# A running sum shared between VectorE and GpSimd in the second pass of a two-pass attention

## The chip, the cores and the metric

The kernel runs on one core of a Trainium2 chip, as one launch. The metric is device time in microseconds (µs), the median of several executions. The engines are TensorE (PE, matrix products into PSUM), VectorE (DVE), ScalarE (ACT), GpSimd (POOL) and SyncE (SP, which issues transfers). Each runs its own instruction list in order and waits for the others by counting semaphores.

## The reference, cut to what matters

The reference runs two transformer-like layers on 128 query rows of width 512. The part that matters is the cross attention of the second layer: 128 queries against 12,544 context rows, 16 heads of 32 numbers each, float32.

```python
B, N, M, D = (2, 1024, 128, 512)
NUM_HEADS = 16
...
return {..., 'wq': ..., 'bq': ..., 'wkv': jax.random.normal(ks[4], (2 * D, D), jnp.float32) * w_std, 'bkv': ..., 'wp': ..., 'bp': ...}
```

Keys and values are the context rows times `wkv` plus a bias; the scores of a head are its queries times its keys, scaled by the root of 1/32; softmax over all 12,544 keys; the weights times the values, divided by the sum of the weights, give the head's output. Around this stand another sparse cross attention, a small self attention with a state-space block, a ternary feed-forward layer, a latent attention and a mixture of 32 experts, all on the same 128 rows.

## The kernel before, in words

Everything is written out by hand: one block of code per engine, in program order, with explicit waits. The second layer's cross attention has two passes over the context, which is cut into 25 blocks of 512 rows (the last has 256).

- First pass, per block: keys and values are projected and written out to DRAM, and the largest score of each query and head is found (`tensor_reduce` at L1376 on VectorE). GpSimd splits the context into an upper and a lower half (L409). GpSimd's code has no more work after that until the small inverse roots of the later norms (`inverse_root`, L386).
- Second pass, in 98 tiles of 128 keys (`NT`, counted by `T`). For each tile:
  - `turned_scores(T)` on TensorE makes the scores with keys on the partitions: four products that put minus the maximum into the banks (L696), then 16 products of keys and queries (L701). It waits for the first half of tile T-1's exponentials, because six PSUM banks are used in turn, four per tile.
  - `weights(T)` on ScalarE takes the exponential in two halves (L1011) into `p_T[T % 2]`, a tile of 128 by 4 by 512 numbers (4 groups of heads), of which there are two. From T = 2 on it waits until tile T-2 is no longer needed: by TensorE (`pv_done`) and by the running sum (`added`).
  - `weigh(T)` on TensorE multiplies the weights with the values (L713), after both halves of the exponential.
  - VectorE adds the tile to the running sum `p_sum` (128 by 2048 numbers; L1391 copies for T = 0, L1394 adds for the other 97).
- Behind the last tile TensorE sums `p_sum` over its partitions (L754, the step `den4`), and VectorE divides (L1397, L1398).

TensorE's code goes in the order scores of T+1, values of T. Keys and values come back from DRAM in blocks of four tiles, on SP's queue, two blocks in flight. All of `p_T` and `p_sum` lies in one large tensor, which the trace calls `big`.

Of the kernel before, what the change touches and what calls it, by code (L numbers as in the profile page):

```python
# [21 lines left out]
ALU = mybir.AluOpType  # L22
# [29 lines left out]
NT = LK // P  # L52
# [71 lines left out]
def build(nc, A, out):  # L124
    with ExitStack() as st:
# [3 lines left out]
        def sem(name):  # L129
            return st.enter_context(nc.semaphore(name))  # L130
# [39 lines left out]
        def R(off, *shape, rows=P):  # L170
            n = 1
            for s in shape:
                n *= s
            v = big[0:rows, off:off + n]
            if len(shape) == 1:
                return v
            names = "abcd"[:len(shape)]
            return v.rearrange(f"p ({' '.join(names)}) -> p {' '.join(names)}",
                               **dict(zip(names, shape)))
# [8 lines left out]
        p_T = [R(o, 4, 512) for o in L1X_T["p"]]  # L188
        p_sum = R(L1X_T["sum"], 4, 512)
# [31 lines left out]
        exp_done = sem("weights_done")  # L221
        pv_done = sem("values_summed")
        added = sem("weights_added")

        first_q = [8 * b for b in range(BLOCKS)]
        PROJECTED = first_q[-1] + 4 + TILES[-1]
# [140 lines left out]
        @block.gpsimd  # L367
        def _(pool):
            nc.gpsimd.memset(mhalf[:, :], -0.5).then_inc(consts_set, 1)
            pool.wait_ge(consts_set, 2)  # L370
            pool.wait_ge(*dve_s["idx"])
            g = R(L0X_T["g"], WIN, D)
            g2 = R(L0X_T["g2"], WIN, P)
            for j in range(WIN):
                pool.indirect_dma_start(out=g[:, j, :], out_offset=None, in_=A["ctx"],
                                        in_offset=bass.IndirectOffsetOnAxis(ap=idx[:, j:j + 1], axis=0)
                                        ).then_inc(gathered, 16)
            for j in range(WIN):
                pool.indirect_dma_start(out=g2[:, j, :], out_offset=None, in_=A["ropek"],
                                        in_offset=bass.IndirectOffsetOnAxis(ap=idx[:, j:j + 1], axis=0)  # L380
                                        ).then_inc(gathered2, 16)

            def inverse_root(n, c, k=1):

                pool.wait_ge(var_ready, n + 1)
                nc.gpsimd.tensor_tensor(rstd[:, c:c + k], var[:, c:c + k], mhalf[:, 0:k], ALU.pow).then_inc(rstd_ready, 1)  # L386

            inverse_root(0, 0)
            inverse_root(1, 1)
            inverse_root(2, 2)  # L390
            t = L0A_T
            ud, Bb = R(t["ud"], DC, P), R(t["Bb"], NS, P)

            for c in range(DC):
                if c == 0:
                    pool.wait_ge(*dve_s["ud2"])
                    pool.wait_ge(*dve_s["Bb2"])
                    pool.wait_ge(*act_s["Bb2"])
                if c >= 2:
                    pool.wait_ge(*dve_s[f"hc{c - 2}"])  # L400
                nc.gpsimd.tensor_tensor(R(t["dB"] + (c % 2) * 2048, NS, P),
                                        ud[:, c, :].unsqueeze(1).broadcast_to([P, NS, P]), Bb,
                                        ALU.mult).then_inc(*pool_s.done(f"dB{c}"))
            inverse_root(3, 3)
            inverse_root(4, 4)
            for b in range(BLOCKS):
                n = KEYS[b]
                pool.wait_ge(ctx_upper, b + 1)
                nc.gpsimd.tensor_tensor(ctx_l[b % 2][:, :, 0:n], ctx_raw[b % 2][:, :, 0:n],  # L409
                                        ctx_h[b % 2][:, :, 0:n].bitcast(F32), ALU.subtract).then_inc(ctx_split, 1)  # L410
            inverse_root(5, 5)
            inverse_root(6, 6, 2)
            inverse_root(7, 8)
# [3 lines left out]
        def _(pe):  # L417
# [287 lines left out]
            def weigh(T):  # L705
                b, kt = T // 4, T % 4
                if kt == 0:
                    pe.wait_ge(v_back[b % 2], 16 * (b // 2 + 1))
                pe.wait_ge(exp_done, 2 * T + 2)
                for g in range(4):  # L710
                    for j in range(4):
                        h = 4 * g + j
                        m = mm(pk[32 * j:32 * j + 32, 6, g * P:(g + 1) * P], v_old[b % 2][:, kt, 32 * h:32 * h + 32],  # L713
                           p_T[T % 2][:, j, g * P:(g + 1) * P], start=(T == 0 and g == 0), stop=(T == NT - 1),
                           skip_group_check=True)
                m.then_inc(pv_done, 1)
# [31 lines left out]
            for T in range(NT):  # L748
                if T + 1 < NT:
                    turned_scores(T + 1)  # L750
                weigh(T)
            pe.wait_ge(added, NT)
            for j in range(4):
                m = mm(pk[32 * j:32 * j + 32, 7, :], ones[:, 0:32], p_sum[:, j, :], start=True, stop=True)  # L754
            m.then_inc(*pe_s.done("den4"))
# [131 lines left out]
        def _(act):  # L887
# [116 lines left out]
            def weights(T):  # L1004
                act.wait_ge(st_done, T + 1)
                if T >= 2:
                    act.wait_ge(pv_done, T - 1)
                    act.wait_ge(added, T - 1)
                for half in range(2):
                    b0 = (4 * T + 2 * half) % 6  # L1010
                    nc.scalar.activation(p_T[T % 2][:, 2 * half:2 * half + 2, :], pk[:, b0:b0 + 2, :], ACT.Exp,  # L1011
                                         scale=scale).then_inc(exp_done, 1)
# [10 lines left out]
            for T in range(NT):  # L1023
                weights(T)
# [44 lines left out]
        def _(dve):  # L1069
            V = nc.vector  # L1070
# [317 lines left out]
            for T in range(NT):  # L1388
                dve.wait_ge(exp_done, 2 * T + 2)
                if T == 0:  # L1390
                    V.tensor_copy(p_sum, p_T[T % 2]).then_inc(added, 1)  # L1391
                else:
                    dve.wait_ge(added, T)
                    V.tensor_tensor(p_sum, p_sum, p_T[T % 2], ALU.add).then_inc(added, 1)  # L1394
            dve.wait_ge(pv_done, NT)
            dve.wait_ge(*pe_s["den4"])
            link(V.reciprocal(R(t["rec"], 512), pk[:, 7, :]))  # L1397
# [247 lines left out]
```

## Time and profile before

| what | µs |
|---|---|
| median of 3 executions (1665.52 to 1672.31) | 1671.12 |
| the profiled execution, its own time | 1671.58 |
| its span, from the first to the last instruction | 1669.8 |
| TensorE busy | 1421.8 |
| VectorE busy | 769.2 |
| ScalarE busy | 486.3 |
| GpSimd busy | 170.8 |
| the second pass, from the first exponential to the end of the last sum | 1099.19 to 1362.98 |

Busy time is the sum over the instructions of an engine. The time outside the span is 1.8 µs. A timeline row gives the start, the duration, the engine, the line and the shapes; instructions that repeat are merged (x32), and the bracket behind is the idle time of the engine before it and whom it waited for.

### The profile page before, as it was taken

Reading aid. Unit: us, or ns where it says so; the run is one execution under the profiler, and the core shown is the slowest. Engines: PE = TensorE matmul, PEld = TensorE weight load, DVE = VectorE, ACT = ScalarE, POOL = GpSimd, SP = SyncE. Lnnn points to the kernel's source line nnn. Section 1 sums busy time; section 2 is a strip of 40 time slices with the busy share of each in tenths; the row PEclk is TensorE's granted clock in tenths of the full one; section 3 lists DMA queues with packets and bytes.
Section 4 is the critical chain, followed back from the end, with each engine's and each line's share of the span. In section 5 each row is a group of like instructions: output and inputs, shape, how many; then the busy total and the mean of one; then the engine's idle time right before and its main releaser. Section 6 shows DMA issues by size and latency. Waiting matters only on the chain.

```text
span 1669.8 us, 26979 instructions
## 1 busy us (share of the span) xinstructions
PE 1421.8 (85%) x12206; PEld 1029.6 (62%) x12206; DVE 769.2 (46%) x564; ACT 486.3 (29%) x663; POOL 170.8 (10%) x64
## 2 busy tenths in 40 slices
PE   1868643577999999999999999879989977689999
PEld 1765532555767777677776777667777756554444
DVE  0433789967133333333333333468888872430000
ACT  0110164411222222222222222147777740111111
POOL 4000004402112121211212121000000000000000
PEclk9959766778999999999999999979999988799999
DMA  9405400031232424242333323295555515317785
GB/s 297 163 1 226 187 0 0 0 130 60 76 124 103 146 82 151 76 151 101 127 115 112 132 95 114 95 363 201 201 204 186 195 65 235 152 39 261 288 288 199
DMA packets 44828, 239.69 MB, mean 144 GB/s; under 512 B 4256, under 2 KB 6304, under 8 KB 25200
## 3 DMA queue, kind: packets, MB, share of 16 engines
q1 hardware_dynamic: 43712, 235.09, 38.2%
q0 software_dynamic: 1008, 2.95, 0.5%
q8 instruction: 93, 1.52, 0.4%
q14 instruction: 15, 0.12, 0.0%
HBM read 186.38 MB, written 51.64 MB: 143 GB/s over the span
## 4 chain that ended last, share of the span: by engine, by line
PE 71%; DVE 12%; issue 7%; ACT 6%; POOL 2%; DMA 1%; SPq 0%; DVEq 0%; POOLq 0%
PE pk L674 17%; PE pk L663 16%; PE pk L834 7%; PE pk L685 6%; PE pk L701 6%; ACT big L1011 6%; DVE big L1298 4%; PE pk L434 4%; PE pk L851 3%; PE pk L696 3%; PE pk L442 3%; PE pk L421 2%; PE pk L713 1%; DVE big L1376 1%; DMA big<-in_kbv 1%
## 5 line engine op out<-in xcount | busy, mean ns | idle before, releaser
L1376 DVE TENSOR_REDUCE big<-pk 128x4 f32<-128x2048 f32 (+1 forms) x100 | 224.9, 2249 | 424.1 <-PE pk L685 424.1
L889 ACT ACTIVATE big<-pk 128x512 f32<-128x512 f32 (+3 forms) x156 | 87.8, 571 | 541.7 <-PE pk L674 321.3
L1394 DVE TENSOR_TENSOR big<-big 128x2048 f32<-128x2048 f32 x97 | 222.3, 2292 | 38.2 <-ACT big L1011 38.0
L1011 ACT ACTIVATE big<-pk 128x1024 f32<-128x1024 f32 x196 | 190.1, 1023 | 91.3 <-PE pk L701 91.3
L996 ACT ACTIVATE big<-pk,cols 128x512 f32<-128x512 f32 (+1 forms) x100 | 67.9, 679 | 183.1 <-PE pk L663 183.1
L685 PE MATMUL pk<-big 32*128 32x512 f32 (+1 forms) x800 | 114.4, 642 | 7.7 <-DVE big L1376 7.7
L834 PE MATMUL pk<-big,xT 128*128 128x512 f32 x256 | 114.9, 592 | 0.0
L701 PEld LDWEIGHTS pk<-big 32*128 32x128 f32 x3136 | 109.2, 191 | 5.5 <-issue 2.1
L713 PE MATMUL pk<-big 128*32 128x128 f32 x3136 | 109.3, 279 | 3.4 <-issue 2.4
L701 PE MATMUL pk<-big 32*128 32x128 f32 x3136 | 108.6, 274 | 1.7 <-issue 1.6
L624 PE MATMUL pk<-big,cst 128*128 128x128 f32 x256 | 45.5, 360 | 69.6 <-DVE big L1302 69.6
L713 PEld LDWEIGHTS pk<-big 128*32 128x32 f32 x3136 | 81.4, 111 | 16.8 <-issue 3.8
L624 PEld LDWEIGHTS pk<-big,cst 128*128 128x128 f32 x256 | 44.0, 272 | 71.2 <-DVE big L1302 71.2
L663 PE MATMUL pk<-ctx_h_a,wkv_h 128*128 128x512 f32 (+1 forms) x208 | 80.2, 386 | 8.8 <-POOL ctx_l_a L409 8.8
L409 POOL TENSOR_TENSOR ctx_l_a<-big,ctx_h_a 128x2048 fp32r<-128x2048 f32 (+1 forms) x13 | 57.3, 4409 | 280.2 <-ACT ctx_h_a L986 280.2
L834 PEld LDWEIGHTS pk<-big,xT 128*128 128x128 f32 x256 | 48.5, 190 | 60.3 <-issue 60.3
L674 PE MATMUL pk<-wkv_h,ctx_h_a 128*128 128x512 f32 x200 | 83.2, 416 | 0.0
L1535 DVE SCALAR_TENSOR_TENSOR big<-pk,big 128x256 f32<-128x256 f32 x32 | 15.4, 484 | 145.9 <-ACT big L1049 145.8
L409 POOL TENSOR_TENSOR ctx_l_b<-big,ctx_h_b 128x2048 fp32r<-128x2048 f32 x12 | 55.2, 4600 | 245.8 <-ACT ctx_h_b L986 245.8
L674 PE MATMUL pk<-wkv_h,ctx_h_b 128*128 128x512 f32 x192 | 80.3, 418 | 0.0
L663 PE MATMUL pk<-ctx_h_a,wkv_l 128*128 128x512 f32 (+1 forms) x208 | 79.9, 384 | 0.0
L663 PE MATMUL pk<-ctx_l_a,wkv_h 128*128 128x512 f32 (+1 forms) x208 | 79.9, 384 | 0.0
(283 smaller groups left out, 2247.4 us busy)
## 6 DMA issues: line engine op xcount, KB each, us to landing
big<-in_moe SPq DMA_DIRECT2D x32, 1024.0 KB, 5.7
big<-in_ctxT SPq DMA_DIRECT2D x24, 1024.0 KB, 7.1
k_spill<-big SPq DMA_DIRECT2D x24, 1024.0 KB, 3.8
v_spill<-big SPq DMA_DIRECT2D x24, 1024.0 KB, 4.8
big<-k_spill SPq DMA_DIRECT2D x24, 1024.0 KB, 4.9
big<-v_spill SPq DMA_DIRECT2D x24, 1024.0 KB, 6.1
big<-in_moe SPq DMA_DIRECT2D x32, 512.0 KB, 3.7
big<-in_w SPq DMA_DIRECT2D x3, 2816.0 KB, 18.8
```

Of the source, the lines that this page charges most:

```text
L409: nc.gpsimd.tensor_tensor(ctx_l[b % 2][:, :, 0:n], ctx_raw[b % 2][:, :, 0:n], ctx_h[b % 2][:, :, 0:n].bitcast(F32), ALU.subtract).then_inc ...
L624: m = mm(pk[:, c // 4, (c % 4) * P:(c % 4 + 1) * P], ident, hc[:, s, :], start=(s == 0), stop=(s == NS - 1))
L663: m = mm(pk[:, 4 + i % 4, 0:n], a[:, c, gs], x[b % 2][:, c, 0:n], start=(c == 0 and j == 0), stop=(c == KC - 1 and j == 2))
L674: m = mm(pk[:, 4 + i % 4, :], x[b % 2][:, c, ks], a[:, c, D:2 * D], start=(c == 0 and j == 0), stop=(c == KC - 1 and j == 2))
L685: m = mm(pk[:, j, 0:n], qT[r, g, :], k_new[b % 2][r, g, 0:n], start=True, stop=True)
L701: m = mm(pk[:, (4 * T + j) % 6, g * P:(g + 1) * P], k_old[b % 2][r, g, kt * P:(kt + 1) * P], qT[r, g, :], start=False, stop=(g == 3), skip ...
L713: m = mm(pk[32 * j:32 * j + 32, 6, g * P:(g + 1) * P], v_old[b % 2][:, kt, 32 * h:32 * h + 32], p_T[T % 2][:, j, g * P:(g + 1) * P], start ...
L834: m = mm(pk[:, b, :], xT[:, c, :], slot[:, c, :], start=(c == 0), stop=(c == KC - 1))
L889: return nc.scalar.activation(dst, src, ACT.Copy)
L1011: nc.scalar.activation(p_T[T % 2][:, 2 * half:2 * half + 2, :], pk[:, b0:b0 + 2, :], ACT.Exp, scale=scale).then_inc(exp_done, 1)
L1376: V.tensor_reduce(peak[:, b, 4 * g:4 * g + 4], pk[:, 0:4, 0:KEYS[b]], AX, ALU.max).then_inc(max_done, 1)
L1394: V.tensor_tensor(p_sum, p_sum, p_T[T % 2], ALU.add).then_inc(added, 1)
```

## The change

GpSimd takes the last of the four head groups of the running sum (the last 512 of 2048 numbers per partition), VectorE keeps the first three. GpSimd gets a semaphore of its own, `added_last`, for which ScalarE (before it writes a buffer again) and TensorE (before `den4`) now wait too.

```diff
@@ gpsimd
                                         ctx_h[b % 2][:, :, 0:n].bitcast(F32), ALU.subtract).then_inc(ctx_split, 1)
+            for T in range(NT):
+                pool.wait_ge(exp_done, 2 * T + 2)
+                if T == 0:
+                    nc.gpsimd.tensor_copy(p_sum[:, 3, :], p_T[T % 2][:, 3, :]).then_inc(added_last, 1)
+                else:
+                    pool.wait_ge(added_last, T)
+                    nc.gpsimd.tensor_tensor(p_sum[:, 3, :], p_sum[:, 3, :], p_T[T % 2][:, 3, :], ALU.add).then_inc(added_last, 1)
             inverse_root(5, 5)
@@ tensor
             pe.wait_ge(added, NT)
+            pe.wait_ge(added_last, NT)
@@ scalar
                     act.wait_ge(added, T - 1)
+                    act.wait_ge(added_last, T - 1)
@@ vector
                 if T == 0:
-                    V.tensor_copy(p_sum, p_T[T % 2]).then_inc(added, 1)
+                    V.tensor_copy(p_sum[:, 0:3, :], p_T[T % 2][:, 0:3, :]).then_inc(added, 1)
                 else:
                     dve.wait_ge(added, T)
-                    V.tensor_tensor(p_sum, p_sum, p_T[T % 2], ALU.add).then_inc(added, 1)
+                    V.tensor_tensor(p_sum[:, 0:3, :], p_sum[:, 0:3, :], p_T[T % 2][:, 0:3, :], ALU.add).then_inc(added, 1)
```

GpSimd's list at the end of the first pass, as it was before (the `ctx_l` rows are the last splits of the context, `rstd` are inverse roots of later norms; the brackets hold the semaphores waited for):

```order
L409 TENSOR_TENSOR ctx_l_a<-big,ctx_h_a 128x2048 [waits ctx_upper_written]
L409 TENSOR_TENSOR ctx_l_b<-big,ctx_h_b 128x2048 [waits ctx_upper_written]
L409 TENSOR_TENSOR ctx_l_a<-big,ctx_h_a 128x4x256 [waits ctx_upper_written]
L386 TENSOR_TENSOR rstd<-var,mhalf 128x1 [waits var_ready]
L386 TENSOR_TENSOR rstd<-var,mhalf 128x2 [waits var_ready]
L386 TENSOR_TENSOR rstd<-var,mhalf 128x1 [waits var_ready]
```

The same place with the change (its lines are numbered one to ten higher):

```order
L410 TENSOR_TENSOR ctx_l_a<-big,ctx_h_a 128x2048 [waits ctx_upper_written]
L410 TENSOR_TENSOR ctx_l_b<-big,ctx_h_b 128x2048 [waits ctx_upper_written]
L410 TENSOR_TENSOR ctx_l_a<-big,ctx_h_a 128x4x256 [waits ctx_upper_written]
L415 COPY big<-big 128x512 [waits weights_done]
L418 TENSOR_TENSOR big<-big 128x512 [waits weights_of_last_heads_added,weights_done] x97
L387 TENSOR_TENSOR rstd<-var,mhalf 128x1 [waits var_ready]
L387 TENSOR_TENSOR rstd<-var,mhalf 128x2 [waits var_ready]
L387 TENSOR_TENSOR rstd<-var,mhalf 128x1 [waits var_ready]
```

One copy and 97 additions now stand between the last split and the first of the late inverse roots.

VectorE's list at the second pass, before (the cast of `neg_max_rows` is the last step ahead of the pass, the reciprocal the first behind it):

```order
L1387 CAST neg_max_rows<-pk 128x512 [waits pe_steps,dve_steps]
L1391 COPY big<-big 128x2048 [waits weights_done,dve_steps]
L1394 TENSOR_TENSOR big<-big 128x2048 [waits weights_added,weights_done] x97
L1397 RECIPROCAL big<-pk 128x512 [waits pe_steps,values_summed]
L1398 TENSOR_TENSOR big<-pk,big 128x512 [waits dve_chain]
```

And with the change:

```order
L1397 CAST neg_max_rows<-pk 128x512 [waits pe_steps,dve_steps]
L1401 COPY big<-big 128x1536 [waits weights_done,dve_steps]
L1404 TENSOR_TENSOR big<-big 128x1536 [waits weights_added,weights_done] x97
L1407 RECIPROCAL big<-pk 128x512 [waits pe_steps,values_summed]
L1408 TENSOR_TENSOR big<-pk,big 128x512 [waits dve_chain]
```

The count and the waits stay, and each instruction has 1536 numbers per partition for 2048.

## Rows read from the trace of the kernel before

**Rows 1.** The page, busiest groups: line, engine, shapes, count | busy, mean ns | idle before, releaser.

```profile
L1394 DVE TENSOR_TENSOR big<-big 128x2048 f32<-128x2048 f32 x97 | 222.3, 2292 | 38.2 <-ACT big L1011 38.0
L1011 ACT ACTIVATE big<-pk 128x1024 f32<-128x1024 f32 x196 | 190.1, 1023 | 91.3 <-PE pk L701 91.3
```

**Rows 2.** Windows, 100 µs of the second pass: busy and count per engine, clock, DMA.

```profile
1200.00:1300.00 100.00, 92.07 (x2544) 76.06 (x2540) 85.10 (x39) 72.22 (x75) 0.00 (x0) 0.98 0.56 197
```

**Rows 3.** Timeline of all engines, one tile of the second pass.

```profile
1135.08 1.94 ACT L1011 ACTIVATE big<-pk 128x1024 f32<-128x1024 f32 x2 [0.61 <-PE pk L701]
...
1136.16 0.50 PE L696 MATMUL pk<-neg_max_rows,ones_r 32*128 32x512 f32 x4
...
1136.50 1.05 PE L701 MATMUL pk<-big 32*128 32x128 f32 x32
1137.05 2.29 DVE L1394 TENSOR_TENSOR big<-big 128x2048 f32<-128x2048 f32 x1 [0.26 <-ACT big L1011]
...
1137.48 1.08 PE L713 MATMUL pk<-big 128*32 128x128 f32 x32
1137.64 1.94 ACT L1011 ACTIVATE big<-pk 128x1024 f32<-128x1024 f32 x2 [0.62 <-PE pk L701]
```

**Rows 4.** Timeline of ScalarE, tiles of the second pass with long waits.

```profile
1159.15 1.94 ACT L1011 ACTIVATE big<-pk 128x1024 f32<-128x1024 f32 x2 [1.48 <-PE pk L701]
...
1252.95 1.94 ACT L1011 ACTIVATE big<-pk 128x1024 f32<-128x1024 f32 x2 [2.75 <-PE pk L701]
...
1256.81 1.94 ACT L1011 ACTIVATE big<-pk 128x1024 f32<-128x1024 f32 x2 [1.92 <-PE pk L701]
...
1319.78 1.94 ACT L1011 ACTIVATE big<-pk 128x1024 f32<-128x1024 f32 x2 [1.76 <-PE pk L701]
```

**Rows 5.** Timeline of GpSimd, the last split product of the state-space block.

```profile
324.68 4.55 POOL L401 TENSOR_TENSOR big<-big 128x2048 f32<-128x2048 f32 x1 [6.68 <-DVE big L1302]
```

**Rows 6.** Timeline of VectorE, the last two scans of the state-space block.

```profile
324.79 8.72 DVE L1298 TENSOR_TENSOR_SCAN big<-big 128x2048 f32<-128x2048 f32 x1
...
336.02 4.42 DVE L1298 TENSOR_TENSOR_SCAN big<-big 128x2048 f32<-128x2048 f32 x1
```

**Rows 7.** Timeline of GpSimd, the first two splits of the context.

```profile
407.65 4.49 POOL L409 TENSOR_TENSOR ctx_l_a<-big,ctx_h_a 128x2048 fp32r<-128x2048 f32 x1
412.10 4.75 POOL L409 TENSOR_TENSOR ctx_l_b<-big,ctx_h_b 128x2048 fp32r<-128x2048 f32 x1
```

**Rows 8.** Timeline of VectorE, the same scaling of a norm at two places.

```profile
362.40 0.55 DVE L1095 TENSOR_SCALAR xn<-xres,sc,rstd 128x512 f32<-128x512 f32 x1 [0.66 <-POOL rstd L386]
...
407.71 4.71 DVE L1095 TENSOR_SCALAR xn<-xres,sc,rstd 128x512 f32<-128x512 f32 x1 [0.66 <-POOL rstd L386]
```

**Rows 9.** Timeline of VectorE, an operation on two tensors of 1024 numbers.

```profile
234.93 1.22 DVE L1278 TENSOR_TENSOR big<-big 128x1024 f32<-128x1024 f32 x1
```

**Rows 10.** GpSimd's groups by line and shape: count | busy, mean ns | idle before, releaser.

```profile
L409 POOL TENSOR_TENSOR ctx_l_a<-big,ctx_h_a 128x2048 fp32r<-128x2048 f32 x12 | 54.9, 4579 | 258.7 <-ACT ctx_h_a L986 258.7
...
L409 POOL TENSOR_TENSOR ctx_l_a<-big,ctx_h_a 128x1024 fp32r<-128x1024 f32 x1 | 2.4, 2370 | 21.5 <-ACT ctx_h_a L986 21.5
```

**Rows 11.** Timeline, the sum of the third tile, and the end of the pass.

```profile
1108.62 2.29 DVE L1394 TENSOR_TENSOR big<-big 128x2048 f32<-128x2048 f32 x1 [1.50 <-ACT big L1011]
...
1360.69 2.29 DVE L1394 TENSOR_TENSOR big<-big 128x2048 f32<-128x2048 f32 x1 [0.26 <-ACT big L1011]
...
1363.04 1.06 PE L754 MATMUL pk<-big,ones 128*32 128x512 f32 x8 [1.25 <-DVE big L1394]
```

**Rows 12.** Windows of 5 µs: the pass's start and its longest gap, columns as in rows 2.

```profile
1100.00:1105.00 5.00, 4.73 (x72) 3.94 (x76) 1.40 (x2) 3.07 (x4) 0.00 (x0) 0.50 1.02 431
...
1250.00:1255.00 5.00, 3.38 (x64) 2.52 (x60) 2.37 (x2) 2.15 (x3) 0.00 (x0) 0.77 0.59 213
```

**Rows 13.** Timeline of ScalarE, the second and the third tile of the pass.

```profile
1102.86 1.94 ACT L1011 ACTIVATE big<-pk 128x1024 f32<-128x1024 f32 x2 [1.72 <-PE pk L701]
1106.65 1.94 ACT L1011 ACTIVATE big<-pk 128x1024 f32<-128x1024 f32 x2 [1.85 <-PE pk L701]
```

More of the change, by code:

```diff
@@ L223, in build @@
         added = sem("weights_added")
+        added_last = sem("weights_of_last_heads_added")
         first_q = [8 * b for b in range(BLOCKS)]
```

## The prediction

> **What bounds the kernel now.** The change touches the second pass alone, so I read that stage and not the page's shares. The page's groups come first: VectorE adds 97 times at 2292 ns, and ScalarE's 196 halves take 1023 ns each [rows 1]. In a window of 100 µs of the pass TensorE is busy for 92, VectorE for 85, ScalarE for 72, GpSimd for nothing [rows 2]. VectorE looks close to the bound, but a share does not say which wait ends last.
>
> The timeline of one tile does [rows 3]. ScalarE starts a tile at 1135.08 and the next at 1137.64: 2.56 µs. Follow that step back. At 1137.64 ScalarE starts, having waited for the scores (L701), which ended at 1136.50 + 1.05 = 1137.55. The score products began at 1136.16, just behind the first half of the exponential (1135.08 + 1.02 = 1136.10). So the loop is half an exponential, then the scores, then the next exponential. The sum is not in it: VectorE starts at 1137.05, ends at 1139.34, and ScalarE needs it only before it writes that buffer again, at the tile behind the next one (about 1140.2). VectorE then idles 0.26 µs before its next sum. Over all 97 sums that idle time is 38.2 µs, and its releaser is ScalarE; ScalarE's own idle time before its halves, 91.3 µs, is all put down to the scores and none to the sum [rows 1].
>
> Some tiles take longer because the scores come late. ScalarE's idle time, 0.61 or a little more as a rule, is 1.48, 2.75, 1.92 and 1.76 in [rows 4]; two more are of the first one's kind (1.18 and 1.50).
>
> **What the change does, part by part.**
>
> *VectorE's sum gets shorter.* 2048 numbers take 2.29 [rows 1] and 1024 take 1.22 [rows 9], so 512 cost 0.535 and 1536 cost 1.755. That is 0.535 less, 97 times 0.535 = 52 µs of busy time, all of it off the loop. Only behind the last tile does TensorE wait for the sum itself (end 1362.98, L754 at 1363.04 [rows 11]). Alone, this edit is worth 0.5 µs.
>
> *GpSimd gets 98 short instructions.* 2048 numbers take it 4.58 and 1024 take 2.37 [rows 10]: 1.10 per 512, so an addition of 512 takes about 1.26. GpSimd has no other work here, and 1.26 fits into 2.56 if it runs beside VectorE's 1.755. The inverse roots queued behind it are needed after the pass only. ScalarE's added wait is one semaphore more for an instruction that has three; the start follows the scores by 0.09 with those three, so I cost it at nothing; its bound, were it another 0.09, is 96 × 0.09 = 9 µs, with no row for it.
>
> *But do the two run beside each other?* Both wait for the same exponential, so they start together every time. The trace has places where both work on SBUF. A scan on VectorE, which reads two tensors as the sum does, takes 4.42 alone; started 0.11 behind a GpSimd product it takes 8.72 [rows 6]. The product ends at 324.68 + 4.55 = 329.23 [rows 5], the scan at 333.51, 4.28 later: it stood until GpSimd was done, with only 0.14 of its 4.42 hidden. Six more scans behind such a product take 8.64 to 8.73. The scaling of a norm takes 0.55 alone and 4.71 when it starts 0.06 behind GpSimd [rows 7, 8]. The other direction has one row: GpSimd's second split starts at 412.10, while that scaling runs to 412.42, and ends at 416.85, in 4.75 for its usual 4.58 [rows 7, 8, 10]. It ends 4.43 behind VectorE's end, with 0.15 of its own time hidden. The two take turns.
>
> No row has a plain two-tensor addition of VectorE against GpSimd. The nearest is the scan, and I take it. The Trainium skill states this as a rule that speaks against the change (SBUF — State Buffer, section Who interferes with whom): a VectorE instruction with two SBUF inputs contends with a GpSimd instruction that reads SBUF, and the one that comes second blocks for the whole of the first. The scans agree (8.72 for 4.42). In the section on the bandwidth-pool intuition the same page gives some 115 ns from VectorE's end to the blocked side's going on; by it, as an estimate, the pair below would be 0.1 longer and the whole some 10 µs more, which the split's 4.43 does not show.
>
> *The price of a pair.* VectorE's turn, counted from GpSimd's end, is 1.755 - 0.14 = 1.62. GpSimd's turn, counted from VectorE's end, is 1.26 - 0.15 = 1.11, and 1.10 straight from the slope; I take 1.10. One pair takes 2.72. That is more than the loop's 2.56, so from the third tile on the pair sets the pace: ScalarE's buffer comes free only when both parts of tile T-2 are added. The other end is a pair with nothing hidden, 1.755 + 1.26 = 3.02; the low end is no contention. I take 2.72 since both turns have a row that measures just such a hand-over.
>
> *The late tiles.* With the pair as the pace, ScalarE has slack. It starts 0.09 behind GpSimd's end, is done 1.94 later, so a sum could start at 2.06 where the pair is free only at 2.72: 0.66. The scores are ready at 0.09 + 1.02 + 0.06 + 1.39 + 0.09 = 2.65, against 2.72 + 0.09: 0.16. A gap up to about 0.8 is swallowed, and the slack is back some six tiles later. Of the six gaps, in excess of the usual 0.64, 0.84, 0.54, 0.86 and 1.12 leave about 0.4 together, and the double one, 2.11 + 1.28, leaves 2.6: about 3.0 µs remain of 6.7.
>
> *The sum.* The first two tiles keep their length, as TensorE's clock is at 0.50 there and they take 3.67 and 3.79 [rows 12, 13]. The third tile's sum starts at 1108.62 [rows 11]. From there 96 pairs: 96 × 2.72 = 261.1, plus 3.0, gives 1372.7 for the end of the last sum. Before, it was 1362.98. The change costs 9.7 µs. On the profiled execution's 1671.58 that gives 1681.3; I predict **1681 µs**. The median shown, 1671.12, is 0.5 lower, within what repeats.
>
> **Rivals.**
>
> 1. *They don't collide.* If a plain addition leaves room for GpSimd where a scan does not, both end within the 2.56 (0.03 + 1.26 and 0.03 + 1.755 behind the exponential), ScalarE is not held, and the last sum ends 0.5 earlier: 1671. This is the case that is not slower. For it: the sum streams twice as fast as the scan (2.29 for 4.42), and no row has it beside GpSimd. Against it: every instruction with SBUF inputs that met GpSimd, of two kinds, stood still.
> 2. *Nothing is hidden at a hand-over*: pair 3.02, 96 × 3.02 = 289.9 plus 2.3 for the late tiles: the last sum ends at 1400.8, 37.8 later: 1709. For it: GpSimd's turn behind VectorE rests on one row, and its instruction there was four times as long. Against it: seven scans with 0.14 hidden.
> 3. *TensorE's clock falls*, since it waits more: at the 0.50 of [rows 12] a tile takes 3.79 [rows 13], and 96 × 3.79 = 364, against 1362.98 - 1108.62 = 254 before, would be 110 µs: 1782. For it: the clock was 0.77 in the window with the longest gap [rows 12]. Against it: gaps here would be some 0.3 per tile, TensorE's 2.40 of work (1136.16 to 1137.48, and 1.08 [rows 3]) in 2.72 being 88%, and at 92% it ran at 0.98 [rows 2].
>
> **How the numbers follow.** The forecast, a pair between 2.66 and 2.87, gets 0.62; its own range is 3.9 to 24 µs more, 1675 to 1696. Rival 1 gets 0.14, rival 2 and what lies between it and the forecast 0.18, rival 3 gets 0.04, anything else 0.02. The range that leaves out about 2 in 10 runs from 1669 (rival 1, and the spread of repeats) to 1710 (rival 2). A measurement of this kernel can tell 0.5%, 8.4 µs, from no change; that is a pair of 2.71, so almost a third of the forecast's chance falls within it. Slower: 0.43 + 0.18 + 0.04 = 0.65. The same: 0.19 + 0.13 = 0.32. Faster: 0.03.
>
> **What would show it.** In the changed kernel's timeline: VectorE's addition some 2.3 long though it has a quarter less to do (it could start at 2.06 and ends at 2.72 + 1.62), GpSimd's up to 2.6 for its 1.26, as each waits out the other; their ends alternate, 1.1 and 1.62 apart. ScalarE's idle time per tile near 0.78, and put down to GpSimd, not to the scores. Tiles 2.72 apart. I am wrong if VectorE's addition takes 1.755 and GpSimd's 1.26 side by side (rival 1), if tiles are 3.0 apart (rival 2), or if the clock reads 0.5 in the middle of the pass (rival 3). Outside the pass nothing should move.

## The result, and the profile after

The change makes the kernel slower by 0.66%: 1679.95 µs (median of 12 executions) against 1668.83, a ratio of 1.0066 with a 95% interval of 1.0044 to 1.0088. That is 11.1 µs more. The prediction was 1681, with 9.7 µs more.

The page's groups of the changed kernel, in the columns of [rows 1]:

```profile
L418 POOL TENSOR_TENSOR big<-big 128x512 f32<-128x512 f32 x97 | 253.2, 2610 | 17.6 <-ACT big L1021 3.9
...
L1404 DVE TENSOR_TENSOR big<-big 128x1536 f32<-128x1536 f32 x97 | 214.4, 2210 | 54.4 <-ACT big L1021 54.4
L1021 ACT ACTIVATE big<-pk 128x1024 f32<-128x1024 f32 x196 | 190.1, 1022 | 99.8 <-POOL big L418 56.7
```

VectorE has a quarter less to add, and its mean goes from 2292 to 2210 ns only. GpSimd's addition of 512 numbers takes 2610. ScalarE's idle time, all due to the scores in [rows 1], is now due to GpSimd's sum for more than half.

The timeline of two tiles shows the new order of things (all engines but GpSimd, whose additions follow end to end and are merged there; compare [rows 3]):

```profile
1130.58 2.27 DVE L1404 TENSOR_TENSOR big<-big 128x1536 f32<-128x1536 f32 x1 [0.47 <-ACT big L1021]
...
1131.35 1.94 ACT L1021 ACTIVATE big<-pk 128x1024 f32<-128x1024 f32 x2 [0.80 <-POOL big L418]
...
1132.43 0.50 PE L704 MATMUL pk<-neg_max_rows,ones_r 32*128 32x512 f32 x4 [0.34 <-ACT big L1021]
...
1132.77 1.06 PE L709 MATMUL pk<-big 32*128 32x128 f32 x32
1133.32 2.28 DVE L1404 TENSOR_TENSOR big<-big 128x1536 f32<-128x1536 f32 x1 [0.47 <-ACT big L1021]
...
1134.10 1.94 ACT L1021 ACTIVATE big<-pk 128x1024 f32<-128x1024 f32 x2 [0.81 <-POOL big L418]
```

The chain that ended last, over the same tiles (start, duration, what), goes through GpSimd alone (`POOLq` is GpSimd's instruction list, `issue` is time in which it waited for nothing that the profile shows):

```profile
1128.63 2.61 POOL big L418
1131.25 0.02 issue
1131.27 0.02 POOLq L417
1131.29 0.09 issue
1131.38 2.62 POOL big L418
```

Read the two together. GpSimd ends at 1131.25. VectorE, which began at 1130.58, ends at 1132.85, 1.60 later: 1536 numbers at its rate of 1.04 ns each (from 2.29 for 2048 and 1.22 for 1024 [rows 1, 9]) are 1.60. GpSimd, which began at 1131.38, ends at 1134.00, 1.15 behind VectorE: 512 numbers at 2.157 ns (from 4.579 µs for 2048 and 2.370 for 1024) are 1.10 [rows 10]. So, by these rates, neither does anything while the other works, and next to nothing is lost at a hand-over. ScalarE starts 0.10 behind GpSimd's end, and tiles are 2.75 apart, 2.745 on the mean of the stretches without gaps. The scores were ready at 1133.83, 0.27 ahead of ScalarE's start.

The first additions of the pass show who waits when VectorE is ahead (timeline of the pass's start):

```profile
1097.07 1.76 DVE L1404 TENSOR_TENSOR big<-big 128x1536 f32<-128x1536 f32 x1 [2.21 <-ACT big L1021]
1097.12 2.85 POOL L418 TENSOR_TENSOR big<-big 128x512 f32<-128x512 f32 x1 [3.07 <-ACT big L1021]
```

Both wake from the same exponential. VectorE is 0.05 earlier and keeps its own 1.76; GpSimd ends at 1099.97, 1.14 behind VectorE's end at 1098.83. This is the row that the trace of before did not have: a plain addition against GpSimd.

One tile earlier the sum begins with a copy on each engine, which reads one tensor and not two; the last row is VectorE's copy in the kernel before, with GpSimd idle:

```profile
1093.44 0.61 POOL L415 COPY big<-big 128x512 f32<-128x512 f32 x1 [55.05 <-ACT big L1021]
1093.48 1.38 DVE L1401 COPY big<-big 128x1536 f32<-128x1536 f32 x1 [4.68 <-ACT big L1021]
...
1101.23 1.23 DVE L1391 COPY big<-big 128x2048 f32<-128x2048 f32 x1 [4.68 <-ACT big L1011]
```

VectorE, 0.04 behind GpSimd, takes 1.38 for 1536 numbers where 2048 took 1.23. So a copy with one input is held up too.

The end of the pass (windows in the columns of [rows 2], the first up to the end of GpSimd's last addition, the second over the sum over partitions, L763):

```profile
1361.00:1364.80 3.80, 1.08 (x32) 0.81 (x32) 2.28 (x1) 0.35 (x1) 3.64 (x2) 0.92 0.00 0
1364.90:1366.90 2.00, 1.93 (x8) 0.22 (x8) 0.00 (x0) 0.00 (x0) 0.00 (x0) 0.50 0.00 0
```

The last addition of GpSimd ends at 1364.78, and the sum over partitions runs at a granted clock of 0.50, the lower of the two levels (1.2 GHz), and takes 1.93 µs where it took 1.06 [rows 11]. TensorE had stood for 2.4 µs before it, and for 1.25 in the kernel before.

The profiled execution itself took 1674.04, only 2.5 above that of before. It reached the pass 7.75 µs sooner (first exponential at 1091.44, against 1099.19), in stages whose instructions are the same in both kernels; single executions of the kernel before differ by up to 15 µs. So the pass is compared from the sum of its third tile on, and the kernels by their medians.

### The profile page after: what moved, and what is told of

Its sections match the earlier page's. It is cut to its first block, busy times and chain, and to the rows that moved or that the text cites. A ratio compares the mean times of both kernels' runs of the same rounds, so it can differ in the third digit from the quotient of the medians.

```text
span 1672.2 us, 27271 instructions
## 1 busy us (share of the span) xinstructions
PE 1411.9 (84%) x12206; PEld 1020.5 (61%) x12206; DVE 761.5 (46%) x564; ACT 486.3 (29%) x663; POOL 424.6 (25%) x162
## 4 chain that ended last, share of the span: by engine, by line
PE 62%; POOL 17%; DVE 12%; issue 7%; DMA 1%; ACT 0%; POOLq 0%; SPq 0%; DVEq 0%
PE pk L682 17%; PE pk L671 16%; POOL big L418 15%; PE pk L843 7%; PE pk L693 6%; DVE big L1308 4%; PE pk L442 3%; PE pk L860 3%; PE pk L450 3%; PE pk L429 2%; DVE big L1386 1%; POOL big L376 1%; DMA big<-in_kbv 1%; DVE big L1292 1%; POOL big L380 1%
## 5 line engine op out<-in xcount | busy, mean ns | idle before, releaser
L418 POOL TENSOR_TENSOR big<-big 128x512 f32<-128x512 f32 x97 | 253.2, 2610 | 17.6 <-ACT big L1021 3.9
L1404 DVE TENSOR_TENSOR big<-big 128x1536 f32<-128x1536 f32 x97 | 214.4, 2210 | 54.4 <-ACT big L1021 54.4
L387 POOL TENSOR_TENSOR rstd<-var,mhalf 128x1 f32<-128x1 f32 (+1 forms) x8 | 4.6, 573 | 336.8 <-DVE var L1103 224.4
```

What stands on the lines that cost most here:

```text
L418: nc.gpsimd.tensor_tensor(p_sum[:, 3, :], p_sum[:, 3, :], p_T[T % 2][:, 3, :], ALU.add).then_inc(added_last, 1)
L1404: V.tensor_tensor(p_sum[:, 0:3, :], p_sum[:, 0:3, :], p_T[T % 2][:, 0:3, :], ALU.add).then_inc(added, 1)
```

## The experiments

Three theories were at hand: the two engines take turns at SBUF; GpSimd is slow by itself (2.61 is simply what it takes); the added waits cost.

**Experiment 1: VectorE's share nearly taken away.** On the changed kernel (in all the edits below, `.then_inc(...)` at the end of these lines, the same on both sides, is left out):

```diff
-V.tensor_copy(p_sum[:, 0:3, :], p_T[T % 2][:, 0:3, :])
+V.tensor_scalar(p_sum[:, 0:3, :], p_T[T % 2][:, 0:3, :], 1.0, None, ALU.add)
...
-V.tensor_tensor(p_sum[:, 0:3, :], p_sum[:, 0:3, :], p_T[T % 2][:, 0:3, :], ALU.add)
+V.tensor_tensor(p_sum[:, 0, 0:16], p_sum[:, 0, 0:16], p_T[T % 2][:, 0, 0:16], ALU.add)
```

> VectorE adds 16 of its 1536 numbers only, from the second tile on (the rest of its sum is left out, and its first copy adds 1); GpSimd's part, its semaphores and all waits are as in the changed kernel. Turn-taking: GpSimd's addition falls from 2.61 to 1.26 us, or up to 1.45 where VectorE's short one is ahead of it; tiles are 2.55 to 2.63 apart and the time is that of the kernel before, within 0.5%. Rival, GpSimd's addition of 512 numbers is slow by itself (2.61 whoever runs beside it, and 0.13 between two): it stays 2.6, tiles stay 2.74 apart, the time stays 0.66% above before. Rival, the added waits cost: also 0.66% above.

Measured: ratio 0.9998 to before (0.9982 to 1.0015). Its groups:

```profile
L1021 ACT ACTIVATE big<-pk 128x1024 f32<-128x1024 f32 x196 | 190.1, 1022 | 90.5 <-PE pk L709 90.5
L418 POOL TENSOR_TENSOR big<-big 128x512 f32<-128x512 f32 x97 | 123.7, 1276 | 135.7 <-ACT big L1021 135.7
```

GpSimd alone needs 1276 ns, and ScalarE waits for the scores again and for nothing else. GpSimd is not slow by itself, and the waits, which are all still there, cost nothing that shows.

**Experiment 2: VectorE as busy, with one input.** On the changed kernel, with the first copy as in experiment 1:

```diff
-V.tensor_tensor(p_sum[:, 0:3, :], p_sum[:, 0:3, :], p_T[T % 2][:, 0:3, :], ALU.add)
+V.tensor_reduce(sc[:, 112:113], p_T[T % 2][:, 0:3, :].rearrange("p a b -> p (a b)"), AX, ALU.add)
```

> In place of its addition VectorE sums up the 1536 numbers of the tile along the row into one number (the running sum of three quarters is left out): one input in SBUF in place of two, and about as long, 1.76 us. GpSimd as in the changed kernel. Turn-taking only between instructions of which VectorE's has two inputs in SBUF: both run side by side, VectorE 1.76, GpSimd 1.26, tiles 2.55 to 2.63 apart, time as before within 0.5%. Rival, whatever VectorE reads in SBUF keeps GpSimd out: GpSimd 2.6, VectorE 2.27, tiles 2.74 apart, 0.66% above before. Rival, GpSimd is slow by itself: the same 0.66%, with VectorE at 1.76 throughout.

Measured: 1.0002 (0.9986 to 1.0019). Its groups:

```profile
L1404 DVE TENSOR_REDUCE sc<-big 128x1 f32<-128x1536 f32 x97 | 170.0, 1753 | 86.4 <-ACT big L1021 86.4
L418 POOL TENSOR_TENSOR big<-big 128x512 f32<-128x512 f32 x97 | 124.2, 1280 | 132.7 <-ACT big L1021 132.7
```

VectorE works for 1753 ns, as long as its addition alone, on the same tile at the same time, and both engines keep their own length. So what collides is not work on SBUF as such. The edit takes away two things at once, though: the second input, and the result of 1536 numbers, which becomes one number. Rows of before bear on both:

```profile
412.45 0.69 DVE L1318 TENSOR_REDUCE sc<-xn 128x1 f32<-128x512 f32 x1
...
251.50 2.48 DVE L1087 COPY big<-pk 128x1024 f32<-128x1024 f32 x2
...
252.85 8.97 POOL L401 TENSOR_TENSOR big<-big 128x2048 f32<-128x2048 f32 x2 [64.42 <-DVE big L1087]
```

The reduction runs within GpSimd's second split (412.10 to 416.85 [rows 7]) and keeps its 0.69, as in experiment 2. The second of the two copies out of PSUM writes 1024 numbers into SBUF while GpSimd's product is under way from 252.85 on, and both keep their lengths (half of each merged row: 1.24, where the same copy takes 1.22 to 1.23 elsewhere, and 4.49, where such a product takes 4.55 [rows 5]): a wide result alone does not collide. But a second input is not needed either: the copy at the start of the pass and the scaling in [rows 8] have one wide input and were held up. What sets them apart from the reduction is not shown here.

**Experiment 5: GpSimd writes and doesn't read.** On the changed kernel:

```diff
-nc.gpsimd.tensor_tensor(p_sum[:, 3, :], p_sum[:, 3, :], p_T[T % 2][:, 3, :], ALU.add)
+nc.gpsimd.memset(p_sum[:, 3, :], 1.0)
```

> From the second tile on GpSimd writes the constant 1 to its 512 numbers and reads nothing (its quarter of the sum is left out); VectorE adds 1536 numbers with two inputs as in the changed kernel. If only GpSimd's reads collide with VectorE's second input: VectorE's addition stays 1.76 throughout and GpSimd's write keeps one length, of well under 1 us (its copy of 512 took 0.61 beside VectorE's); time as before within 0.5%. Rival, any use of SBUF by GpSimd collides: one of the two becomes longer by about the other's length (VectorE above 2, or GpSimd above 1.76), though a pair still fits into 2.55 and the time is as before.

Measured: 0.9987 (0.9965 to 1.0009). Its groups:

```profile
L1404 DVE TENSOR_TENSOR big<-big 128x1536 f32<-128x1536 f32 x97 | 170.6, 1759 | 89.3 <-ACT big L1021 89.3
...
L418 POOL MEMSET big<- 128x512 f32 x97 | 51.0, 525 | 208.5 <-ACT big L1021 208.5
```

VectorE's two-input addition keeps 1759 beside a GpSimd that only writes. So VectorE's addition collides with GpSimd's reading, and not with its writing.

**Experiments 3 and 4: other sizes of GpSimd's share,** 256 and 1024 of the 2048 numbers (`s_flat` and `p_flat` are `p_sum` and `p_T` as rows of 2048; shown for 256; the other kernel has 1024 for 1792; the copies for T = 0 are split likewise):

```diff
-V.tensor_tensor(p_sum[:, 0:3, :], p_sum[:, 0:3, :], p_T[T % 2][:, 0:3, :], ALU.add)
+V.tensor_tensor(s_flat[:, 0:1792], s_flat[:, 0:1792], p_flat[T % 2][:, 0:1792], ALU.add)
...
-nc.gpsimd.tensor_tensor(p_sum[:, 3, :], p_sum[:, 3, :], p_T[T % 2][:, 3, :], ALU.add)
+nc.gpsimd.tensor_tensor(s_flat[:, 1792:], s_flat[:, 1792:], p_flat[T % 2][:, 1792:], ALU.add)
```

> GpSimd takes 256 of the 2048 numbers, VectorE 1792; all is computed. Turn-taking: VectorE's turn 1792/1536 x 1.60 = 1.87, GpSimd's 0.59, a pair 2.46, below the loop of scores and exponentials at 2.55 to 2.63: time as before within 0.4%, ScalarE's waits put down to the scores. Rival, the added waits cost something by themselves: 0.66% above before, as with 512. Rival, GpSimd slow by itself: about 1.3 for 256, as before.

> GpSimd takes half of the sum, VectorE the other half; all is computed. Turn-taking: VectorE's turn 1.07, GpSimd's 2.25, a pair 3.32: 96 x (3.32 - 2.745) = 55 us above the changed kernel, about 66 us or 3.9% above before. Rival, GpSimd slow by itself (5.1 per 1024 numbers): tiles 5.2 apart, 245 us or 15% above before. Rival, the two would run side by side at their own 1.22 and 2.37: as before, as 2.37 is below the loop. Rival, added waits: 0.66% above.

Measured: 256 gives 1.0004 (0.9988 to 1.002), 1024 gives 1.036 (1.0339 to 1.0381). The groups with 256:

```profile
L419 POOL TENSOR_TENSOR big<-big 128x256 f32<-128x256 f32 x97 | 237.4, 2447 | 24.6 <-ACT big L1022 12.2
...
L1405 DVE TENSOR_TENSOR big<-big 128x1792 f32<-128x1792 f32 x97 | 196.5, 2026 | 64.0 <-ACT big L1022 64.0
L1022 ACT ACTIVATE big<-pk 128x1024 f32<-128x1024 f32 x196 | 190.1, 1022 | 91.6 <-PE pk L710 91.6
```

and ScalarE's timeline with 1024:

```profile
1205.35 1.94 ACT L1022 ACTIVATE big<-pk 128x1024 f32<-128x1024 f32 x2 [1.36 <-POOL big L419]
1208.66 1.94 ACT L1022 ACTIVATE big<-pk 128x1024 f32<-128x1024 f32 x2 [1.37 <-POOL big L419]
1211.96 1.94 ACT L1022 ACTIVATE big<-pk 128x1024 f32<-128x1024 f32 x2 [1.36 <-POOL big L419]
```

With 256 GpSimd's addition takes 2447 ns for what is 0.55 µs of work at its rate, and costs nothing: it starts, stands until VectorE is done (VectorE's own 2026 ns are hardly lengthened: 2.02 µs would follow from the rate above), and ends in time; ScalarE waits for the scores alone. With 1024 tiles are 3.30 apart, against 3.32 worked out from the turns and 5.2 or 2.55 by the rivals. The total was a little less than expected (61 µs above before, for 66). So the pair's price is a sum of two turns, and the loop hides it up to about 2.55.

**Experiments 6 to 8: another loop under the same sum.** If the loop of exponential and scores sets the pace before the change, shortening it must pay, and with the change must not. The scores take seven banks in turn, so that they wait for one bank's exponential and not for two:

```diff
-mm(pk[:, (4 * T + j) % 6, :], ones_r[r, :], neg_max_rows[r, :], ...)
+mm(pk[:, (4 * T + j) % 7, :], ones_r[r, :], neg_max_rows[r, :], ...)
...
-for half in range(2):
-    b0 = (4 * T + 2 * half) % 6
-    nc.scalar.activation(p_T[T % 2][:, 2 * half:2 * half + 2, :], pk[:, b0:b0 + 2, :], ACT.Exp, scale=scale).then_inc(exp_done, 1)
+k = 0
+while k < 4:
+    b0 = (4 * T + k) % 7
+    m = 1 if k == 0 else min(4 - k, 7 - b0)
+    e = nc.scalar.activation(p_T[T % 2][:, k:k + m, :], pk[:, b0:b0 + m, :], ACT.Exp, scale=scale)
+    k += m
+    if k in (1, 4):
+        e.then_inc(exp_done, 1)
```

The products of keys and queries take the same banks. The values' sum moves from bank 6 to 7, and the final sum of weights from 7 to 6. Experiment 6 is this on the kernel before, 7 on the changed kernel, 8 with 128 numbers on GpSimd.

> The kernel before, with no work on GpSimd; the scores take seven PSUM banks in turn in place of six (the values' sum moves to the eighth, the final sum of weights to one that is free by then), and ScalarE takes each tile as one bank and then the other three (two instructions, or three where the ring wraps). Scores of the next tile then wait for the first bank's exponential (0.6) and not for two (1.02). If the loop of exponential and scores sets the pace and the sum does not: the loop falls to 0.60 + 0.06 + 1.39 + 0.09 = 2.14, below TensorE's own 2.40 a tile, so tiles come 2.40 apart, 96 x 0.16 = 15 us or 0.9% below before, with VectorE's addition still 2.29. Rival, VectorE's sum is close to the pace (2.29 and its start): tiles stay above 2.5, no gain.

> Seven banks together with the change (a quarter of the sum on GpSimd); all is computed. Turn-taking: the pair at 2.745 sets the pace, whatever the loop of scores and exponentials could do (2.34 to 2.40 with seven banks): tiles 2.74 to 2.75 apart, time within 0.3% of the changed kernel's, 0.4 to 0.7% above before, so the gain of the seven banks is lost whole. Rival, the change puts some 0.18 a tile on the loop (a wait, a slower start): 2.34 to 2.40 plus 0.18, about 2.55, the time of before.

> Seven banks, and 128 of the 2048 numbers on GpSimd; all is computed. In the run with seven banks VectorE's sums stood end to end at 2.40 in some stretches and TensorE's work at 2.34 in others. Turn-taking: a pair is 1920/1536 x 1.60 + 0.28 + 0.03 = 2.31, below both, so those stretches go from 2.40 to 2.34: up to 0.06 x 50 tiles = 3 us below the run with seven banks, 0.9 to 1.2% below before. Rival, a hand-over costs something for each pair even where there is slack: 0.1 x 96 = 10 us above the run with seven banks.

Measured: 0.9908 (0.9885 to 0.993), 1.0077 (1.0048 to 1.0105) and 0.9913 (0.9887 to 0.994) of before. ScalarE's timeline in experiment 6 (a tile's pieces are merged into one row, x2 here, x3 where the ring wraps):

```profile
1190.43 1.94 ACT L1013 ACTIVATE big<-pk 128x512 f32<-128x512 f32 x2 [0.39 <-DVE big L1398]
1192.83 1.94 ACT L1013 ACTIVATE big<-pk 128x512 f32<-128x512 f32 x2 [0.46 <-DVE big L1398]
1195.22 1.94 ACT L1013 ACTIVATE big<-pk 128x512 f32<-128x512 f32 x2 [0.46 <-DVE big L1398]
```

Tiles are 2.40 apart here, and in other stretches 2.34. Where it is 2.40, ScalarE waits for VectorE's sum: with the loop out of the way the whole sum, 2.29 and its restart, is the next bound. The expectation had 2.40 as TensorE's pace; that the number fits is luck, as TensorE goes at 2.34 where the sum lets it. In experiment 7 it is the turns again:

```profile
L418 POOL TENSOR_TENSOR big<-big 128x512 f32<-128x512 f32 x97 | 253.4, 2612 | 17.5 <-ACT big L1023 4.0
...
L1408 DVE TENSOR_TENSOR big<-big 128x1536 f32<-128x1536 f32 x97 | 216.7, 2234 | 52.3 <-ACT big L1023 52.3
```

The same 2612 on GpSimd, tiles 2.75 apart, and the whole gain of the seven banks gone. Experiment 8 has its groups of sums at

```profile
L1409 DVE TENSOR_TENSOR big<-big 128x1920 f32<-128x1920 f32 x97 | 212.8, 2194 | 32.0 <-ACT big L1024 25.9
...
L419 POOL TENSOR_TENSOR big<-big 128x128 f32<-128x128 f32 x97 | 196.3, 2024 | 49.8 <-ACT big L1024 39.5
```

and tiles 2.33 to 2.34 apart also where experiment 6 has 2.40. Some 3 µs would follow from that, which these intervals cannot tell; that a hand-over does not cost 10 µs they can. Seven banks with the sum left on VectorE beat both kernels: the one before by 0.9%, the changed one, by the two ratios, by 1.6%.

## Why the prediction was right, point by point

- **The loop.** That half an exponential and the scores set the pace, and not the sum, was read from [rows 3]. Experiment 6 shows it: the loop was cut, the sum was not, and tiles went from 2.55 to 2.40 or less. Experiment 1 shows the other half: with nearly no sum on VectorE the time is that of before.
- **The turns.** The step from the scan to the plain addition was the forecast's weakest, and it held: 1.60 for 1.62 on VectorE's side, 1.14 to 1.15 for 1.10 on GpSimd's, a pair of 2.745 for 2.72. Experiments 1, 2 and 5 take away one side each (VectorE's work, its second input together with its wide result, GpSimd's reading), and the turns go each time. The rule of the Trainium skill (SBUF — State Buffer, section Who interferes with whom) says as much: two SBUF inputs on VectorE against a GpSimd instruction that reads, not one that only writes. These runs agree, with VectorE's addition at 1.76 µs beside the write and 2.28 beside the read. The 115 ns that the same page measured, on a transfer whose descriptors GpSimd writes, did not appear here; GpSimd's addition lost 0.04 to 0.05. One argument against rival 1, that every VectorE instruction with inputs in SBUF that met GpSimd stood still, was wrong: the reduction at 412.45 did not, in the same trace. The forecast did not hang on it, since the addition behaved as the scan did.
- **The sum.** From the third tile's sum (1100.78) to the last end (1364.78) are 264.0 µs, 254.4 before: 9.6 more, for 9.7 forecast. That it comes so close is luck: two of its terms were off and cancel. The 96 pairs are 263.5 for 261.1. The late tiles leave 0.5 for 3.0: the double gap of [rows 4] did not come back in this execution (behind the first three tiles the longest idle time of ScalarE is 1.39), and the first pairs of the pass still ran at the loop's pace.
- **What was missed.** The price of TensorE standing at the end of the pass: L763 at half the clock, 0.9 µs. With it the pass costs some 10.5, and the medians show 11.1. The length of the wait alone does not settle it: the same sum took 1.06 to 1.07 after 1.65 to 1.66 in experiments 3 and 6, and 1.74 after 1.56 in experiment 8. The 1681 itself lies closer to 1679.95 than the costs do to each other, as the median of before moved from 1671.12 to 1668.83 with more executions.
- **The rivals.** No collision (1671) and nothing hidden (1709) were both excluded by 2.745. The measured interval begins at 0.44%, below the 0.5% that the prediction named as the least it could tell; that the pass became longer rests on the tiles, 2.745 apart for 2.55. The clock, once it had risen at the start of the pass, did not fall before its last tile; the same window as [rows 2] has TensorE busy for 88 of 100 µs at 1.00:

```profile
1200.00:1300.00 100.00, 88.07 (x2477) 72.65 (x2468) 81.40 (x37) 70.86 (x74) 94.78 (x37) 1.00 0.55 193
```

## What to carry to other kernels

Before work is moved from VectorE to GpSimd, look in the trace for a place where an instruction of the same kind as VectorE's meets GpSimd on SBUF (here additions, scans, scalings and copies within SBUF were held up, a reduction was not), and whether the later one's length grows by the earlier one's: if it does, their times add up, and a share pays only while the sum of both turns stays below what else sets the pace. Then ask whether the engine that is relieved sets the pace at all: 85% busy is not a bound, and here the loop beside it was worth 0.9% when it was shortened. A long instruction may be a waiting one, and wait for free (2447 ns for 256 numbers, at no cost).

## What the runs showed that was not expected

The hand-over is nearly free: the pairs came out within 0.05 µs of the bare rates at both sizes where they set the pace (2.745 for 2.70 with 512, 3.30 for 3.28 with 1024). A copy with one input was held up by GpSimd as well (1.38 µs for 1536 numbers, where 2048 took 1.23 alone), and a reduction with one input was not (1753 ns). And TensorE's clock was at 0.50 for the final sum after a wait of 2.4 µs in the changed kernel, where it was at 1.00 after one of 1.25 before.
